# Softmax division with tokens on partitions, one modulation for all batches, second norm on GpSimd, value products in three pieces

**Profile.** One profiled execution on the slowest core, in us unless ns is written; L12 is line 12 of the kernel. 1 busy time (PEld: TensorE's weight loads), 2 busy tenths in 40 slices (PEclk: granted clock), 3 DMA queues, 4 the chain that ended last, 5 costly groups with the idle time before them and its releaser, 6 DMA issues.

```text
span 799.7 us, 17974 instructions
## 1 busy us (share of the span) xinstructions
PE 649.6 (81%) x5274; PEld 413.8 (52%) x5276; DVE 524.6 (66%) x1970; ACT 432.8 (54%) x860; POOL 283.7 (35%) x327
## 2 busy tenths in 40 slices
PE   2965199988989889889889898899845897999970
PEld 0322165655665656556556565566523564655550
DVE  5896174678578686676776767757753984444445
ACT  4983077756667567557666575676601343334330
POOL 4466006027026025223322422620200276254553
PEclk9999599999899999899999899999976999899995
DMA  3589513315314315314323332331071583222217
GB/s 50 129 178 240 156 47 131 102 65 149 92 56 149 110 40 151 112 52 126 109 80 110 101 101 87 125 100 67 16 220 47 160 259 91 54 59 60 60 28 210
DMA packets 84480, 85.63 MB, mean 107 GB/s; under 512 B 11703, under 2 KB 71225, under 8 KB 84444
## 3 DMA queue, kind: packets, MB, share of 16 engines
q1 hardware_dynamic: 81884, 80.96, 35.7%
q0 software_dynamic: 2560, 4.22, 1.5%
HBM read 48.41 MB, written 27.30 MB: 95 GB/s over the span
## 4 chain that ended last, share of the span: by engine, by line
PE 50%; DVE 20%; issue 11%; ACT 6%; POOL 6%; DMA 4%; SPq 2%; DVEq 1%; ACTq 0%; POOLq 0%
PE turned_bank L1357 15%; PE score_bank L1341 6%; PE turned_bank L1530 6%; PE y_bank L1373 5%; POOL sorted_rows L706 4%; PE turned_bank L1360 4%; DVE later L953 3%; ACT probs L737 2%; DVE biased L991 2%; DVE probs L1091 2%; PE misc L1392 2%; PE misc L1321 2%; DMA kf<-feature_terms 1%; PE misc L1309 1%; DVE later L1055 1%
## 5 line engine op out<-in xcount | busy, mean ns | idle before, releaser
L991 DVE CUSTOM_DVE_ANT_0 biased<-score_bank,bias 128x512 f32<-128x512 f32 (+3 forms) x512 | 227.5, 485 | 116.7 <-PE score_bank L1341 104.5
L1357 PE MATMUL turned_bank<-ident,biased 128*128 128x128 f32 x1280 | 231.8, 293 | 8.9 <-ACT biased L744 8.8
L737 ACT ACTIVATE probs<-turned_bank 128x512 f32<-128x512 f32 (+1 forms) x384 | 182.5, 524 | 93.3 <-PE turned_bank L1357 93.2
L1357 PEld LDWEIGHTS turned_bank<-ident,biased 128*128 128x128 f32 x1280 | 163.0, 147 | 48.3 <-issue 21.0
L1360 PE MATMUL turned_bank<-neg_ident,rowmax 128*128 128x128 bf16 x768 | 156.1, 225 | 0.0
L744 ACT ACTIVATE biased<-biased,neg_max 128x512 f32<-128x512 f32 x128 | 92.5, 723 | 73.7 <-DVE neg_max L999 73.7
L1341 PE MATMUL score_bank<-kf,qf 48*128 48x512 bf16 (+3 forms) x512 | 83.4, 317 | 49.9 <-DVE last_max L991 24.4
L1530 PE MATMUL turned_bank<-bias 128*128 (+1 forms) x160 | 88.8, 637 | 10.0 <-issue 6.2
L659 POOL TENSOR_TENSOR rstd<-var_eps,neg_half 128x4 f32<-128x4 f32 x16 | 16.3, 1020 | 222.3 <-DVE var_eps L948 222.3
L1341 PEld LDWEIGHTS score_bank<-kf,qf 48*128 48x128 bf16 x512 | 28.9, 96 | 117.4 <-DVE rowmax L991 42.2
L1360 PEld LDWEIGHTS turned_bank<-neg_ident,rowmax 128*128 128x128 bf16 x768 | 87.4, 114 | 0.0
(11 more groups left out here) (191 smaller groups left out, 985.2 us busy)
## 6 DMA issues: line engine op xcount, KB each, us to landing
qf<-feature_terms SPq DMA_DIRECT2D x64, 192.0 KB
kf<-feature_terms SPq DMA_DIRECT2D x64, 192.0 KB
bias<-biased SPq DMA_DIRECT2D x11, 640.0 KB, 6.0
feature_terms<-parts SPq DMA_DIRECT2D x16, 384.0 KB, 4.3
feature_terms<-parts SPq DMA_DIRECT2D x16, 256.0 KB, 2.1
bias<-_L_ffn_gate_up_proj_dram SPq DMA_DIRECT2D x16, 256.0 KB
bias<-later SPq DMA_DIRECT2D x5, 640.0 KB, 6.2
sorted_rows<-empty_row SPq DMA_DIRECT2D x6, 516.0 KB, 5.1
```

The source lines that it names most:

```text
L737: act.activation(probs[:, c0:c0 + n], turned_bank[k][:, 0:n], ACT.Exp).then_inc(turned_free, 1)
L991: last = V.tensor_tensor_reduce(out=biased[:, s, OFF[i]:OFF[i] + n], in0=score_bank[k][:, c0:c0 + n], in1=bias_v[:, h, OFF[i]:OFF[i] + n], ...
L1357: last = mm(dst, biased[:, s, OFF[i] + j * P:OFF[i] + j * P + P], ident[:, :], is_transpose=True, start=True, stop=(i == NQ - 1))
```

**Starting point.**

| what | value |
|---|---|
| time, median of 3 runs (lowest to highest) | 801.19 us (799.59 to 801.81) |
| the profiled execution: its time, its span | 801.4 us, 799.7 us |
| busy: TensorE, VectorE, ScalarE, GpSimd | 649.6 us (81%), 524.6 us (66%), 432.8 us (54%), 283.7 us (35%) |
| mean granted TensorE clock, share of full | 0.926 |
| chain that ended last: PE, DVE, issue, ACT, POOL | 50%, 20%, 11%, 6%, 6% |
| one block of value products of four heads (L1373), on the chain | 2.29 us |
| products for v (L1326); for one half's denominators (L1380); for q or k (L1321); transposes of a batch (L1309); logits (L1404); on the chain | 1.09; 0.86; 0.86; 0.85; 0.80 us |
| VectorE, mean of one: normalize in norm2 (L953, 128x128), modulate2 (L1055, L1057, 128x512) | 890, 1546, 1638 ns |
| the same normalize in norm 1 (L953, 128x128) | 335 ns |
| ScalarE, a head: one shift, three exponentials | 0.62 and 1.43 us in time |

**Task.**

```python
mod = (silu(c) @ wmod).reshape(8, 6, 1, -1)
sa, ca, ga, sb, cb, gb = (mod[:, m] for m in range(6))
ga = (2 * (ga >= 0) - 1) * max(abs(ga), 0.25)      # gb likewise
h = layernorm(x) * (1 + ca) + sa
q, k, v = split(h @ Wqkv + bqkv)                   # 16 heads of 8 channels
att = softmax(q @ k.T / sqrt(8) + fire_bias)       # causal, 512 x 512 for each head
x = x + ga * ((att @ v) @ Wproj + bproj)
h = layernorm(x) * (1 + cb) + sb
x = x + gb * ffn(h)                                # router h @ w_router.T, 16 experts, shared expert
```

**Patch.** The change does the following.

- The output of the value products is copied to SBUF as before, but then transposed, so that tokens lie on the partitions (`natural`). The row sums are then a column for each token and head, and VectorE takes a reciprocal of 128x32 and multiplies (`y_divide`). The divided result is transposed back (`turn_y`) and copied (`copy_yTd`). The products with the selection matrix, the Ln and Exp on ScalarE and the correction step on GpSimd go.
- q, k and v are arranged with other head orders, so that both halves of the channels are projected by one matrix: four products in place of eight.
- The modulation of all batches is made once, in batch 0, by one product of 8 rows, stored in DRAM, and broadcast from there for each batch. The gate is multiplied into the projection matrix and into the bias of the projection (`residual_prep`, on GpSimd), so that the residual on VectorE is one operation in place of three.
- Norm 2 and its modulation go from VectorE to GpSimd (`norm2`), except for the last batch.
- The value products of four heads are made in three pieces behind three heads in place of one block. The work of the next and of the previous batch stands behind other heads.

```diff
-POST = ("den1", "mod", "proj", "h2T", "logits")
+POST = ("nat1", "turn_y", "proj", "h2T", "logits")
 PREP = ("xT", "q", "k")
-ORDER = ("V", "den1", "mod", "xT", "proj", "q", "k", "den0", "h2T", "logits")
+ONCE = ("mods",)
+ORDER = ("mods", "V", "xT", "nat1", "q", "turn_y", "k", "proj", "nat0", "h2T", "logits")
 def jobs(post, prep):
-    return [j for j in ORDER if (post or j not in POST) and (prep or j not in PREP)]
+    return [j for j in ORDER if (post or j not in POST) and (prep or j not in PREP) and not (post and j in ONCE)]
...
+                if not post:
+                    sp.wait_ge(misc_used, first_job(b) + jobs(post, prep).index("mods") + 1)
+                    sp.dma_start(mod_d, mods.rearrange("p m c -> p (m c)")).then_inc(mods_stored, 16)
...
+                sp.dma_start(modbc.rearrange("p m c -> p (m c)"), mod_d[ds(b, 1), 0:4 * C].to_broadcast([P, 4 * C]))\
+                  .then_inc(modbc_loaded, 16)
...
+            def residual_prep(b):
+                pool.wait_ge(modbc_loaded, b * 16 + 16)
+                pool.tensor_tensor(Wproj_b[:, :], Wproj[:, :], modbc[:, 0, :], ALU.mult).then_inc(wproj_ready, 1)
+                pool.wait_ge(xr_loaded, b * 16 + 16)
+                pool.tensor_tensor(xr[:, :, :], xr[:, :, :], modbc[:, 1:2, :].to_broadcast([P, NQ, C]), ALU.add)\
+                    .then_inc(xr_ready, 1)
+            def norm2(b):
+                pool.wait_ge(rstd2_ready, b + 1)
+                pool.sem_inc(pool_waits_passed, 1)
+                for i in range(NQ):
+                    last = pool.tensor_scalar(xr[:, i, :], x1[:, i, :], mv2[:, i, 0:1], rstd2[:, i:i + 1],
+                                              ALU.subtract, ALU.mult)
+                last.then_inc(norm2_step, 1)
+                pool.wait_ge(norm2_step, b * 2 + 1)
+                pool.tensor_tensor(xr[:, :, :], xr[:, :, :], modbc[:, 2:3, :].to_broadcast([P, NQ, C]), ALU.mult)\
+                    .then_inc(norm2_step, 1)
+                pool.wait_ge(norm2_step, b * 2 + 2)
+                pool.tensor_tensor(xr[:, :, :], xr[:, :, :], modbc[:, 3:4, :].to_broadcast([P, NQ, C]), ALU.add)\
+                    .then_inc(h2_ready, 1)
...
                 if post:
-                    divide(b - 1, 1)
-                for n in range(8):
-                    if n == 2 and post:
-                        power(b - 1, var_eps2, rstd2, var2_ready, rstd2_ready)
-                    if prep:
+                    residual_prep(b - 1)
+                if prep:
+                    for n in range(8):
                         split_step(b + 1, job["q" if n < 4 else "k"] - n // 4, n)
-                divide(b, 0)
+                if post:
+                    power(b - 1, var_eps2, rstd2, var2_ready, rstd2_ready)
+                    norm2(b - 1)
             batch(0, False, True)
...
-            def take_den(b, pair, job):
+            def copy_yTd(job):
                 act.wait_ge(misc_ready, job + 1)
-                act.wait_ge(y_divided, b * 2 + pair + 1)
-                act.activation(den[:, :], misc[:, :], ACT.Copy)
-                act.activation(inv_den[:, :], misc[:, :], ACT.Ln).then_inc(misc_used, 1)
-                act.wait_ge(misc_used, job + 1)
-                act.activation(inv_den[:, :], inv_den[:, :], ACT.Exp, scale=-1.0).then_inc(inverse_ready, 1)
-            def take_mod(b, job):
-                act.wait_ge(misc_ready, job + 1)
-                act.activation(modbc[:, :, :], misc[:, :].rearrange("p (m c) -> p m c", m=4), ACT.Copy)\
-                   .then_inc(misc_used, 1)
+                act.activation(yTd[:, :], misc[:, :], ACT.Copy).then_inc(misc_used, 1)
...
                         shift(b, h + 1)
                     elif prep:
                         shift(b + 1, 0)
-                    if h == 0 and post:
+                    if h == 2 and post:
+                        act.wait_ge(misc_ready, first_job(b))
                         y_copy(b - 1, 1)
-                    if h == 8:
-                        if post:
-                            act.wait_ge(misc_ready, job["proj"] + 1)
+                    if h == 3 and prep:
+                        modulate(b + 1, job["xT"])
+                    if h == 5 and prep:
+                        take_qk(0, job["q"])
+                    if h == 6 and post:
+                        copy_yTd(job["turn_y"])
+                    if h == 7 and prep:
+                        take_qk(1, job["k"])
+                    if h == 10:
                         y_copy(b, 0)
-                    if h == 1 and post:
-                        take_den(b - 1, 1, job["den1"])
-                    if h == 3 and post:
-                        take_mod(b - 1, job["mod"])
-                    if h == 10:
-                        take_den(b, 0, job["den0"])
-                    if h == 5 and prep:
-                        modulate(b + 1, job["xT"])
-                    if h == 7 and prep:
-                        take_qk(0, job["q"])
-                    if h == 9 and prep:
-                        take_qk(1, job["k"])
...
+            def make_mods(job):
+                dve.wait_ge(misc_ready, job + 1)
+                m = misc[0:B, :].rearrange("p (m c) -> p m c", m=4)
+                g2 = m[:, 0:4:3, :]
+                V.tensor_scalar(sgn, g2, 0.0, 2.0, ALU.is_ge, ALU.mult)
+                V.tensor_copy(mods[:, 3, :], m[:, 1, :])
+                V.tensor_scalar(mods[:, 2, :], m[:, 2, :], 1.0, None, ALU.add)
+                chain(V.tensor_scalar(absg, g2, -1.0, None, ALU.mult))
+                chain(V.tensor_tensor(absg, absg, g2, ALU.max))
+                chain(V.tensor_scalar(absg, absg, 0.25, None, ALU.max))
+                chain(V.scalar_tensor_tensor(mods[:, 0:5:4, :], sgn, -1.0, absg, ALU.add, ALU.mult))
+                V.tensor_tensor(mods[:, 1, :], mods[:, 0, :], bproj_bc[0:B, :], ALU.mult).then_inc(misc_used, 1)
+            def y_divide(b, pair, job):
+                dve.wait_ge(misc_ready, job + 1)
+                carry_wait()
+                y = misc[:, :].rearrange("p (i h e) -> p i h e", i=NQ, e=2 * HD)
+                V.reciprocal(inv_den[:, :, :], y[:, :, :, HD]).then_inc(inverse_ready, 1)
+                dve.wait_ge(inverse_ready, b * 2 + pair + 1)
+                V.tensor_tensor(y_nat[:, :, C // 2 * pair:C // 2 * pair + C // 2].rearrange("p i (h d) -> p i h d", d=HD),
+                                y[:, :, :, 0:HD], inv_den[:, :, :].unsqueeze(3).to_broadcast([P, NQ, H // 2, HD]),
+                                ALU.mult).then_inc(misc_used, 1)
             def bc4(ap):
                 return ap.unsqueeze(1).to_broadcast([P, NQ, C])
             def residual(b, job):
-                n0 = post_base(b) + GATE_STEPS
                 dve.wait_ge(misc_ready, job + 1)
+                dve.wait_ge(xr_ready, b + 1)
                 if not (isinstance(b, int) and b == 0):
                     dve.wait_ge(x1_stored, b * 16)
-                V.tensor_tensor(x1[:, :, :], misc[:, :].rearrange("p (i c) -> p i c", i=NQ), bc4(bproj_bc[:, :]),
-                                ALU.add).then_inc(misc_used, 1)
-                dve.wait_ge(misc_used, job + 1)
-                V.tensor_tensor(x1[:, :, :], x1[:, :, :], bc4(modbc[:, 0, :]), ALU.mult).then_inc(norm_step, 1)
-                dve.wait_ge(norm_step, n0 + 1)
-                dve.wait_ge(xr_loaded, (b + 1) * 16)
-                V.tensor_tensor(x1[:, :, :], x1[:, :, :], xr[:, :, :], ALU.add).then_inc(x1_ready, 1)
+                V.tensor_tensor(x1[:, :, :], misc[:, :].rearrange("p (i c) -> p i c", i=NQ), xr[:, :, :], ALU.add)\
+                 .then_inc(x1_ready, 1)
+                dve.wait_ge(x1_ready, b + 1)
+                dve.sem_inc(misc_used, 1)
...
             def batch(b, post, prep):
                 job = {j: first_job(b) + n for n, j in enumerate(jobs(post, prep))}
                 for h in range(H):
                     maxima(b, h)
-                    if h == 1:
+                    if h == 1 and prep:
+                        norm1_stats(b + 1)
+                    if h == 2 and not post:
+                        make_mods(job["mods"])
+                    if h == 2 and prep:
+                        norm1_apply(b + 1)
+                    if h == 3:
                         if post:
                             dve.wait_ge(av_done, b * 4 + 2)
                         take_v(b, job["V"])
-                        if post:
-                            make_silu_col(b - 1)
-                    if h == 3 and prep:
-                        norm1_stats(b + 1)
-                    if h == 4 and post:
-                        gates(b - 1, job["mod"])
-                    if h == 4 and prep:
-                        norm1_apply(b + 1)
                     if h == 5 and post:
-                        finish_gates(b - 1)
-                    if h == 8 and post:
+                        y_divide(b - 1, 1, job["nat1"])
+                    if h == 9 and post:
```

(118 more changed lines are left out.)

144 lines of the change are left out of this document (52 added, 92 removed).

**Predicted.** TensorE was taken to bound the batch loop wherever nobody delays it. About 9 us saved a batch, 63 over seven batches, plus some 4 from batch 0 and the end gave 67 us, so 735 us, 80% range 714 to 766.

**Effect.** New time over old: 0.940, so faster.

The kernel after takes 754.09 us (median of 4 runs, 749.97 to 762.12) against 801.4 us before, 47 us less. The ratio, 0.940 with a 95% interval of 0.935 to 0.944, leaves out the run of 762.12 us, which fell in the slower state; the median of the other three is 753.13 us.

What follows compares the result with a forecast made beforehand.

Steps and rivals of the forecast that it cites:

- The places of the detours: Batch loop: TensorE waits from 274.82 to 300.03 (denominators, gates) and 312.30 to 330.11 us (norm 2, modulation).
- TensorE bounds the loop, and the rest are detours in which it waits: Batch loop: of 64.4 us a batch, about 51.7 are TensorE work and 12.7 detours in which it waits.
- Norm 2 holds VectorE for 6.5 us, so moving it is a large part of the gain: Batch loop, from 318.3 us: norm 2 and modulation hold VectorE 6.5 us; the stretch takes 17.8 us for 12.2 of work.
- Denominators and gates cost 4.7 us a batch: From 274.82 to 300.03 us: 25.2 us for 20.5 of TensorE work, through denominators on ScalarE, then gates on VectorE.
- About 3 of the 11.3 us of detours remain, as waits for the misc bank and for the division: Batch loop after the change: about 3 of 11.3 us of waits stay, so a batch saves about 9 us.
- TensorE's work falls by 0.9 us a batch, from 51.7 to 50.8: Each batch: TensorE loses denominators 1.7, modulation 0.9, half the projection 0.9; gains three transpose sets at 0.85 us; net -0.9.
- GpSimd's norm 2 just fits, in about 6 us: GpSimd in each batch: norm 2 takes perhaps 6 us, with roughly 8 us before TensorE transposes its result.
- Batch 0 and the end give 4 us: Batch 0 and the end, where denominators, gates and two residual steps go: some 4 us more saved.

**Why the prediction was right, and what it missed.**

The forecast was 735 us with a range of 714 to 766. Measured were 754 us: faster as forecast, inside the range, but 47 us saved where 66 were forecast. The places of the detours were right, their cause was not seen, and a new wait took back some 20 us or more; that the sum landed inside the range owes something to its width.

The main cause of the gain is that GpSimd no longer divides beside VectorE. In the old kernel GpSimd did four operations of 128x512 for each half of the heads, and VectorE's operations on operands in SBUF that ran at the same time were held up: normalize took 890 ns in place of 339, the multiplication of modulation 1546 in place of 691, the gates 1257 in place of 420 and 294. With nothing taken out of the old kernel but those GpSimd operations it took 753.8 us, a gain of 46, as much as the whole change. GpSimd's time was by itself in nobody's way: in the old kernel no piece of it stands on the chain of waits of batches 1 to 7. When four GpSimd operations that nobody waits for were put beside norm 2 into a kernel that had taken 760.9 us, it took 797.8, as long as the kernel before. The overlap alone can thus cost 37 us. That the two figures of 46 and 47 agree is partly chance: the new kernel also pays for a wait that the old one had not, and without it takes 728.3 us. So the other parts of the change were worth some 25 us beyond the end of the collision (753.8 less 728.3), and the wait for a load ate them.

By the Trainium skill, page "SBUF — State Buffer", section "Who interferes with whom", GpSimd's SBUF ports are the second pair of VectorE's, and an operation of VectorE with two SBUF inputs or in a two-port mode blocks against one of GpSimd that reads SBUF, where the one that started first keeps them for its whole length. The traces agree: in the old kernel the slowed operations ended behind one of GpSimd's, those on the gates by 0.15 to 0.29 us, the multiplications by 0.55, and with the idle GpSimd work four normalizes took 4.18 us beside four GpSimd operations in 4.39.

Point by point:

- *TensorE bounds the loop, and the rest are detours in which it waits.* Right. The forecast gave about 51 us of TensorE work to a batch of 64. With the load of x issued a batch ahead, the last detour, a batch took 52.3 us, and TensorE was busy 207.3 of 209.0 us. The change made 63.0 into 56.5. The batch that the forecast was read from took 64.4 us, 1.4 more than the mean of six, and that alone put some 10 us too much into seven batches.
- *Norm 2 holds VectorE for 6.5 us, so moving it is a large part of the gain.* The detour was there: without norm 2 the old kernel took 771.6 us against 798.8. But the move alone is not what ended it, and what it is worth depends on its neighbours. With norm 2 put back on VectorE the new kernel took 772.0 us, 18 more. With the value products in one block as well it took 760.9, and with the block alone 759.9, so that beside the block the move is worth 1 us: TensorE has 2.29 us of work there while VectorE does norm 2. The 6.5 us were taken as the price of the work, when 2.6 were, and the rest was GpSimd's. The profile said so ahead of the run: the same normalize stood in the table with 890 and with 335 ns.
- *Denominators and gates cost 4.7 us a batch.* The detour was there, and VectorE's operations on the gates were some 40% of it: without them the old kernel took 783.9 us against 797.4, 1.9 us in each of seven batches (3.1 by the batches of the two profiled executions). ScalarE's part was not priced alone.
- *About 3 of the 11.3 us of detours remain, as waits for the misc bank and for the division.* This is the step that missed most. Some 4.4 us remained (18.60 us for 145 products that take 14.23 in the kernel with the early load), and in neither of these waits. The change calls for x two heads earlier, behind head 1 and not head 3, but issues its load where it was, behind the features in SyncE's queue and 6.5 us from landing. VectorE waited 3.2 us a batch for it, and TensorE's clock fell after it. With nothing but this load issued in the batch before, the new kernel took 728.3 us, 26 less (21 by the ratios to the old kernel beside it, 0.913 against 0.940) and 7 below the forecast.
- *TensorE's work falls by 0.9 us a batch, from 51.7 to 50.8.* It did not: a batch that hardly waits took 52.3 us. The transposes were priced at 0.85 us from a row at half the clock and take 0.44 to 0.59, but the value products in three pieces take 0.99 + 0.78 + 0.79 = 2.56 us against 2.29 in one block, four times a batch, 1.1 us.
- *GpSimd's norm 2 just fits, in about 6 us.* It took 7.1 us with the power and ended 3.1 us before TensorE wanted it. It does not slow VectorE's maxima beside it: they stayed at 0.69, 0.55, 0.41 and 0.29 us. They read one operand from PSUM. The section of the Trainium skill named above says that one SBUF input outside the two-port modes does not contend, and this trace agrees.
- *Batch 0 and the end give 4 us.* 0.3 and 3.7: from the last value products to the logits 7.5 us were won, and 3.9 lost in the experts, where GpSimd's first scatter of rows starts 4.5 us after the rows are masked and not 1.0. Why was not tried.

A clock effect made each wait dearer than the sum had it. After norm 2 in the old kernel TensorE ran 4.5 us at a granted clock of 0.50, after the load in the new one 6.6 us at 0.54; by that clock an estimated half of such a stretch is lost on top of the wait. In the kernel with the early load the loop ran at 1.00.

What stays open is the size of the 46 us. The old kernel without norm 2 on VectorE gained 27 and without the gates 13.5, 41 in sum, and without GpSimd's division it gained 46 though VectorE still did both. The detours may cost more together than each alone, but no run took both out. The idle work shows, in another kernel, that 3.1 us more of VectorE's time a batch are enough for 37.

**What to carry to other kernels.**

Before work is moved off an engine, compare the durations of equal operations along the trace: where the same shape takes 2 or 3 times as long, look for the neighbour that runs beside it, and price the work at its short duration. Here ending the neighbour gave 46 us, and moving the work gave 1 to 18. When a consumer is moved ahead in a loop, move the issue of its load too, and put it a whole iteration ahead where the buffer allows. A large block of products can be a shelter for another engine's longest work: norm 2 on VectorE cost 1 us beside the block of 2.29 us and 18 beside the pieces.

**What the runs showed of the hardware.**

- VectorE's operations on SBUF and GpSimd's on SBUF run one after another when they meet: 128x128 normalize 339 ns alone, 1104 ns beside 128x512 multiplications of 1039 ns; 128x512 multiplication 691 alone, 1546 beside GpSimd. GpSimd's own were slowed less: in the old kernel its 128x512 multiplications took 1.28 us beside the maxima and up to 1.59 beside VectorE's multiplications. The maxima, with one operand in PSUM, were not slowed.
- After 2 to 3 us of waiting (2.8 of 10.5 us in the kernel before, 2.1 of 5.9 in the one after, 2.9 of 7.2 with the idle GpSimd work) TensorE ran 4.5 to 6.6 us at about half the clock (0.50 to 0.54). With the idle work, 3.1 us more on VectorE cost 5.1 us a batch.
